# The first ticks of an attention phase: where the projection weights are loaded, which bank the first quad's second half uses, and when the masks are made

## The edit

The query and key weights become a tile of the whole kernel, and the feed-forward phase loads them behind its own weights. The first quad's second half is projected into bank 0 without waiting for SIDE; the engines that read it read bank 0. ScalarE's mask copies, VectorE's triangle and the waits for the four loads move from ahead of all ticks to tick 10 of the lead-in. No arithmetic changes.

```diff
-def ffn_phase(nc, XN, XT, P, ident, w1, b1, w2, b2_all):
+def ffn_phase(nc, XN, XT, P, ident, w1, b1, w2, b2_all, wqk, wqk_sb, wqk_loaded):
...
             for dst, src in ((b1_sb, b1), (b2_sb, b2_all.partition_broadcast(128))):
                 sync.dma_start(dst[:, :], src).then_inc(w2_loaded, 16)
+            sync.dma_start(wqk_sb[:, :, :], wqk).then_inc(wqk_loaded, 16)
...
+    def qk_bank(Q, half):
+        return 0 if (Q, half) == (0, 1) else 3
...
         def _(sync):
-            sync.dma_start(wqk_sb[:, :, :], wqk).then_inc(first_loaded, 16)
             sync.wait_ge(const_pool, 1)
...
         def _(pe):
-            pe.wait_ge(first_loaded, 16)
+            pe.wait_ge(wqk_loaded, 16)
...
             def project_qk(Q, half):
-                side_bank(SIDE_JOB["qk", (Q, half)])
+                if (Q, half) != (0, 1):
+                    side_bank(SIDE_JOB["qk", (Q, half)])
+                bank = qk_bank(Q, half)
...
-                    last = nc.tensor.matmul(P[:, SIDE, :], wqk_sb[:, k, i * 128:(i + 1) * 128],
+                    last = nc.tensor.matmul(P[:, bank, :], wqk_sb[:, k, i * 128:(i + 1) * 128],
                                             XT[:, k, here:here + CH], start=(k == 0), stop=(k == 1))
...
         def _(act):
-            act.wait_ge(loaded, 16 * 4)
-            nc.scalar.copy(mask[:, :, :], mask_in).then_inc(mask_ready, 1)
-            nc.scalar.copy(eye[:, :], ident[:, :]).then_inc(mask_ready, 1)
-            nc.scalar.copy(causal[:, CH - 128:CH], mask_in[:, 0, 0:128]).then_inc(mask_ready, 1)
-            act.wait_ge(mask_ready, 3)
-            act.wait_ge(const_dve, 5)
-            act.wait_ge(const_pool, 1)
+            act.wait_ge(const_dve, 4)
+
+            def make_masks():
+                act.wait_ge(loaded, 16 * 4)
+                nc.scalar.copy(mask[:, :, :], mask_in).then_inc(mask_ready, 1)
+                nc.scalar.copy(eye[:, :], ident[:, :]).then_inc(mask_ready, 1)
+                nc.scalar.copy(causal[:, CH - 128:CH], mask_in[:, 0, 0:128]).then_inc(mask_ready, 1)
+                act.wait_ge(mask_ready, 3)
+                act.wait_ge(const_dve, 5)
+                act.wait_ge(const_pool, 1)
...
             for b, l in ALL_TICKS:
                 T = b * TICKS + l
+                if (b, l) == (-1, 10):
+                    make_masks()
...
-            pool.wait_ge(const_dve, 5)
-            pool.wait_ge(loaded, 16 * 4)
...
+                if (b, l) == (-1, 10):
+                    pool.wait_ge(const_dve, 5)
+                    pool.wait_ge(loaded, 16 * 4)
...
-            dve.wait_ge(loaded, 16 * 4)
-            nc.vector.tensor_scalar(R.upper[:, :], mask_in[:, 0, 0:128], -1.0, None, ALU.is_lt).then_inc(R.const_ready, 1)
-            dve.wait_ge(R.const_ready, 2)
-            nc.vector.memset(spare[:, 3:4], 0.0).then_inc(const_dve, 1)
-            dve.wait_ge(const_dve, 5)
+            dve.wait_ge(const_dve, 4)
             dve.wait_ge(lns.half, 1)
-            dve.wait_ge(mask_ready, 3)
+
+            def make_upper():
+                dve.wait_ge(loaded, 16 * 4)
...
+                dve.wait_ge(mask_ready, 3)
...
+                if (b, l) == (-1, 10):
+                    make_upper()
```

More of the change, by code:

```diff
@@ L1352, in _, with attn_phase @@
                 ln_dve(nc, dve, ln, lns, c)
-def attn_phase(nc, XN, XT, P, ident, wqk, wv, wo, bo, masks, R, router_w, router_b, pads, slots):
+def attn_phase(nc, XN, XT, P, ident, wqk_sb, wqk_loaded, wv, wo, bo, masks, R, router_w, router_b, pads, slots):
     HD = 16
@@ L1479, in sem @@
             return ctx.enter_context(nc.semaphore(name))
-        wqk_sb = sb("a_wqk_sb", [128, 2, 4 * 128])
         wv_sb = sb("a_wv_sb", [128, 2, D])
@@ L1514, in attn_phase @@
         keys_raised = sem("a_keys_raised")
-        first_loaded = sem("a_first_loaded")
         side_ready = sem("a_side_ready")
@@ L1845, in high @@
                     act.wait_ge(parts_out, Q * PARTS_SENT)
-                nc.scalar.activation(parts[:, 0, half * CH:(half + 1) * CH], P[:, SIDE, :], ACT.Copy,
+                nc.scalar.activation(parts[:, 0, half * CH:(half + 1) * CH], P[:, qk_bank(Q, half), :], ACT.Copy,
                                      scale=scale[:, 0:1]).then_inc(hi_ready, 1)
@@ L2010, in _ @@
             nc.vector.memset(R.sel[:, :, :], 0.0).then_inc(R.count_ready, 1)
-            dve.wait_ge(loaded, 16 * 4)
-            nc.vector.tensor_scalar(R.upper[:, :], mask_in[:, 0, 0:128], -1.0, None, ALU.is_lt).then_inc(R.const_ready, 1)
-            dve.wait_ge(R.const_ready, 2)
-            nc.vector.memset(spare[:, 3:4], 0.0).then_inc(const_dve, 1)
-            dve.wait_ge(const_dve, 5)
-            dve.wait_ge(lns.half, 1)
-            dve.wait_ge(mask_ready, 3)
+            dve.wait_ge(const_dve, 4)
+            dve.wait_ge(lns.half, 1)
+            def make_upper():
+                dve.wait_ge(loaded, 16 * 4)
+                nc.vector.tensor_scalar(R.upper[:, :], mask_in[:, 0, 0:128], -1.0, None, ALU.is_lt).then_inc(R.const_ready, 1)
+                dve.wait_ge(R.const_ready, 2)
+                nc.vector.memset(spare[:, 3:4], 0.0).then_inc(const_dve, 1)
+                dve.wait_ge(const_dve, 5)
+                dve.wait_ge(mask_ready, 3)
             def remainder(Q, half):
@@ L2022, in remainder @@
                     dve.wait_ge(lo_ready, Q * 2 + half - 1)
-                nc.vector.scalar_tensor_tensor(rest[half][:, :], P[:, SIDE, :], scale[:, 0:1],
+                nc.vector.scalar_tensor_tensor(rest[half][:, :], P[:, qk_bank(Q, half), :], scale[:, 0:1],
                                                parts[:, 0, half * CH:(half + 1) * CH], ALU.mult,
@@ L2558, in block_kernel @@
         XT = ctx.enter_context(nc.sbuf_tensor("XT", [128, 2, TOK], FP32))
-        ffn_phase(nc, XN, XT, P, ident, T["f_w1"], T["f_b1"], T["f_w2"], T["f_b2"])
+        wqk_sb = ctx.enter_context(nc.sbuf_tensor("a_wqk_sb", [128, 2, 512], FP32))
+        wqk_loaded = ctx.enter_context(nc.semaphore("a_wqk_loaded"))
+        ffn_phase(nc, XN, XT, P, ident, T["f_w1"], T["f_b1"], T["f_w2"], T["f_b2"],
+                  T["a_wqk"], wqk_sb, wqk_loaded)
         R = Routing(lambda name, shape, dt=FP32: ctx.enter_context(nc.sbuf_tensor(name, shape, dt)),
                     lambda name: ctx.enter_context(nc.semaphore(name)))
-        attn_phase(nc, XN, XT, P, ident, T["a_wqk"], T["a_wv"], T["a_wo"], T["a_bo"], T["a_masks"],
+        attn_phase(nc, XN, XT, P, ident, wqk_sb, wqk_loaded, T["a_wv"], T["a_wo"], T["a_bo"], T["a_masks"],
                    R, T["e_rw"], T["e_rb"], T["e_pads"], slots)
```

## What the kernel has to compute

```python
q = proj(Wq) * scale          # scale = 1/sqrt(16)
k = proj(Wk)
v = proj(Wv)
# heads 0 to 7: causal mask; heads 8 to 15: causal and at most 64 tokens back
scores = jnp.einsum('bhsd,bhtd->bhst', qh, kh)
scores = jnp.where(mask, scores, NEG_INF)
w = jax.nn.softmax(scores, axis=-1)
return jnp.einsum('bhst,bhtd->bhsd', w, vh)
```

## Baseline

| what | value |
|---|---|
| median of 3 runs | 2397.83 us |
| profiled execution, its own time | 2399.49 us |
| its span in the profile | 2397.4 us |
| TensorE busy, share of the span | 1979.8 us, 83% |
| VectorE busy | 1574.2 us, 66% |
| ScalarE busy | 1179.9 us, 49% |
| GpSimd busy | 1329.9 us, 55% |
| mean granted TensorE clock | 0.921 of full speed |
| start of the attention phase | at 1261.1 us of the span |
| first score matmul | at 1296.31 us |

### Its profile

How to read it: one execution, slowest core, us unless ns; L and a number is a source line. 1 busy time by engine, 2 the same in 40 slices (tenths; PEclk the granted TensorE clock), 3 DMA queues, 4 the chain that set the end, 5 groups by cost and what they waited for, 6 DMA issues and landing times. The chain is left out here.

```text
span 2397.4 us, 29674 instructions
## 1 busy us (share of the span) xinstructions
PE 1979.8 (83%) x8682; PEld 1129.3 (47%) x8700; DVE 1574.2 (66%) x3332; ACT 1179.9 (49%) x1864; POOL 1329.9 (55%) x1222
## 2 busy tenths in 40 slices
PE   6887878796979787758975788988888859999993
PEld 2333333343334333227872244543545446888882
DVE  1988989898989898972563756565564522222485
ACT  4574838474656566327751355464552611333330
POOL 1888889797979888856741223223221167200475
PEclk9899999899999998898996799999999869999996
DMA  4323140404050504001004344424342036444573
GB/s 174 131 84 109 39 155 36 156 8 185 1 191 2 190 2 182 0 19 72 18 1 95 58 91 86 82 54 81 66 85 41 19 111 229 150 139 132 186 243 116
DMA packets 91611, 228.78 MB, mean 95 GB/s; under 512 B 20208, under 2 KB 37248, under 8 KB 82880
## 3 DMA queue, kind: packets, MB, share of 16 engines
q1 hardware_dynamic: 73216, 188.71, 24.2%
q0 software_dynamic: 13824, 37.77, 6.9%
q10 hardware_dynamic: 4416, 0.53, 0.2%
HBM read 152.11 MB, written 69.99 MB: 93 GB/s over the span
## 5 line engine op out<-in xcount | busy, mean ns | idle before, releaser
L925 POOL TENSOR_TENSOR m_dbu<-m_u,m_bc 128x512 f32<-128x512 f32 x512 | 637.1, 1274 | 4.5 <-POOL m_u L919 3.4
L704 PE MATMUL P<-m_g,ident 128*128 128x512 f32 x1024 | 521.8, 644 | 140.1 <-DVE m_g L1003 138.6
L831 ACT ACTIVATE P<-m_z,a_neg 128x512 f32<-128x512 f32 x512 | 336.3, 683 | 340.8 <-DVE m_g L1003 187.7
L704 PEld LDWEIGHTS P<-m_g,ident 128*128 128x128 f32 x1024 | 190.4, 199 | 445.3 <-DVE m_g L1003 254.5
L1828 ACT ACTIVATE a_pT<-P 128x512 f32<-128x512 f32 (+1 forms) x416 | 218.9, 561 | 205.6 <-PE P L1728 69.8
L1003 DVE TENSOR_TENSOR m_g<-P,m_bc 128x512 f32<-128x512 f32 x384 | 258.1, 672 | 12.2 <-PE P L704 12.2
L994 DVE TENSOR_TENSOR_SCAN P<-P,m_dbu 128x512 f32<-128x512 f32 x192 | 228.7, 1218 | 43.1 <-ACT P L831 27.3
L994 DVE TENSOR_TENSOR_SCAN P<-P,m_state,m_dbu 128x512 f32<-128x512 f32 x192 | 239.6, 1279 | 20.3 <-POOL m_dbu L925 13.0
L905 POOL TENSOR_TENSOR m_g<-m_h,m_bc 128x512 f32<-128x512 f32 x128 | 164.3, 1283 | 111.8 <-PE P L704 56.4
L2431 POOL DMA_INDIRECT e_late<-e_ys,r_index x96 | 97.4, 1014 | 213.5 <-DMA e_ys<-e_y 185.4
L2039 DVE CUSTOM_DVE_ANT_0 P<-P,a_causal 128x128 f32<-128x128 f32 (+3 forms) x256 | 124.3, 499 | 85.2 <-PE P L1690 83.6
(11 more groups left out here) (314 smaller groups left out, 3579.7 us busy)
## 6 DMA issues: line engine op xcount, KB each, us to landing
m_bc<-bc_scratch SPq DMA_DIRECT2D x64, 1024.0 KB, 6.8
e_xin<-e_xs SPq DMA_DIRECT2D x76, 256.0 KB, 2.9
e_ys<-e_y SPq DMA_DIRECT2D x76, 256.0 KB, 2.1
e_xs<-m_blank SPq DMA_DIRECT2D x8, 1600.0 KB, 13.7
a_scratch<-a_parts SPq DMA_DIRECT2D x16, 768.0 KB, 3.4
a_qs<-a_scratch SPq DMA_DIRECT2D x96, 128.0 KB, 5.0
a_ks<-a_scratch POOLq DMA_DIRECT2D x96, 128.0 KB, 5.2
e_wts<-in_e_w SPq DMA_DIRECT2D x16, 512.0 KB, 14.3
```

The costliest lines, as they stand in the source:

```text
L704: nc.tensor.matmul(P[:, Y[dt % 2], :], ident[:, :], g[:, r, :], start=(q == 0 and r == 0), stop=(q == 3 and r == 3)).then_inc(summed, 1)
L831: nc.scalar.activation(P[:, r, :], delta[half][:, dt, :], ACT.Exp, scale=a_neg[:, dt, q * 4 + r:q * 4 + r + 1]).then_inc(dA_ready, 1)
L925: nc.gpsimd.tensor_tensor(dbu[:, r, :], du[half][:, dt, :], bc[:, q * 4 + r, :], ALU.mult).then_inc(dbu_ready, 1)
```

## Expected

The prediction took a serial 35.2 us stretch at attention's start, with no engine full, as the bound. The send 8.2 us earlier, nearly all reaching the end, plus a few tenths, gave 2389.4 us, range 2385.5 to 2394.5.

## Timing with the edit

About level: a run takes 0.32% less time than it did.

The changed kernel takes 2394.23 us (median of 20 runs, 2383.25 to 2402.65), the kernel before 2400.69 us (median of 20, 2394.41 to 2409.53). The ratio is 0.9968 with a 95% interval of 0.9957 to 0.9980, which is 7.7 us less, 4.8 to 10.3. The profiled execution took 2396.25 us, its span is 2394.3 us and its mean granted clock 0.922.

A forecast was written before the change was run, and what follows sets the result against it.

The forecast's parts named there:

- the serial start: Attention's start to its first score matmuls, 35.2 us: each step waits for the one before; the send moves 8.2 us earlier.
- few tenths: In attention's start, a somewhat faster second projection (old price 3.78 us) adds a few tenths of a us to the gain.
- three waits: Attention's start: TensorE waits for projection weights until 1265.12, masks hold ScalarE, the second half shares the first one's bank.
- the early load: Feed-forward phase: the extra 512 KB queues behind that phase's weights; TensorE is busy 6.96 us with sums, so nothing is charged.
- The way to slower: First score ticks: half speed throughout makes them 43.5 us, 12.9 us more, kernel ending at 2402.3 us; chance of slower 0.04.
- nearly all of it reaches the end: Attention after the first send: every later tick hangs on those stacks, so nearly all of the 8.2 us reaches the end.

## Looking back

### Why the prediction was right, and where its sizes were off

**The main cause.** The kernel got faster because the first quad's projected queries and keys (its parts) leave for DRAM 9.0 us earlier and its first scores start 8.4 us earlier, in a stretch in which everything waits for them; that reaches the end. Over 20 runs each, the change was worth 7.7 us (4.8 to 10.3). Holding only that send back by 32.05 us in the changed kernel made it 35 us slower, with some 6 us either way: within that, the send's time reaches the end whole. A higher clock explains little of it: the mean granted clock was 0.923 over the 20 runs of the changed kernel and 0.922 over seven other runs of the kernel before, and a straight line through the 20 runs gives 1.4 us for a step of 0.001.

**Right: the serial start and its sum.** The prediction let TensorE project both halves from the opening of the phase, kept the 3.42 us of casts behind, and moved the send 8.2 us. TensorE did start with the phase, and from the second half's first cast to the send it took 3.4 us. The term that was mis-sized is the two projections: put at 3.43 + 3.78 = 7.2 us, they took 6.3 us back to back, so the send gained 9.0 us. The "few tenths" allowed for that were nearly a whole microsecond. The granted clock shows why: in the kernel before, TensorE stood still for 4.14 us between the halves and the second one ran at 0.50 of full speed (1.2 GHz) throughout; without that pause the clock was 0.50 for the first 5.3 us and 1.00 (2.4 GHz) for the rest, and the last two of the eight matmuls took 0.63 and 0.59 us instead of some 1.06. The trip of the parts through DRAM gave 0.7 us of it back in this pair (17.1 us from send to first scores, before 16.4); in a repeat of both kernels it took 16.7 us in either.

**What each part is worth.** The prediction named three waits and did not weigh them. Undone one at a time in the changed kernel, the masks ahead of the casts cost 5.8 us at the send, the load inside the phase 3.6 us, the shared bank 3.0 us, in one profile each. They overlap: together they were worth 9.0 us. That the masks would have hidden an earlier load alone, since ScalarE stood still for them until 9.8 us into the phase, is argued from the timeline; it was not run.

**Right: the early load is free.** The prediction charged nothing for loading the weights in the feed-forward phase. That phase took 186.5 us before and 186.5 us after; over eight profiles of all the kernels it took 185.1 to 186.7 us in the five with the early load and 186.5, 186.4 and 183.0 us in the three without. In the short one, the changed kernel with the load put back into attention, VectorE's pass over the first weight took 2.29 us instead of at least 4.00; why stays open, and as the kernel before shows the long time twice without the early load, nothing here lays the missing 3.5 us to that load.

**Right: the clock did not take the gain.** The way to slower was that TensorE would run the first 48.7 us of scores at half speed throughout. Their granted clock was 0.71 before and 0.71 after, with 30.7 and 30.4 us of TensorE.

**Right in the mean, not in one profile: nearly all of it reaches the end.** The two profiled spans differ by only 3.1 us; 7.1 us of the lead went between the fourteenth quad's send and the end of attention, where the granted clock was 0.84 in the changed kernel and 0.87 in the one before. Profiled once more, both kernels turned round there (228.4 us at 0.89 for the changed one, 234.1 us at 0.86 for the one before), so the loss belongs to the run. What sets the clock lower in one run than in another stays open. By the trace's clock records the longer of the first pair had 74.5 us at 1.2 GHz, the shorter 60.0 us: 14.5 us more at the lower level, 7.1 us longer. The Trainium skill (TensorE: Matmul & The Clock Gate, Terms) puts the loss at the time spent throttled times one minus the granted share, here a half. The first pair agrees with that; in the second, 16.2 us more at the lower level (67.5 against 51.3) went with 5.6 us, about a third, so there the rule gives too much.

**The level.** The forecast of 2389.4 us lies 4.8 us under the measured 2394.23, which is only 0.3 us inside the upper end of the stated range (2385.5 to 2394.5); that the time fell inside is in part luck. Of the 4.8 us, 2.9 us are the starting point: the kernel before had a median of 2397.83 us in the 3 runs that the forecast started from and 2400.69 us in 20. The rest, 2.0 us, is the gain: the two medians of 20 lie 6.5 us apart where 8.4 was forecast. The ratio of the runs puts the gain at 7.7 us, with 8.4 well inside its interval.

### What to carry to other kernels

At the start of a phase, write down for each engine what it waits for before the first result leaves, and move everything that the first result does not need behind it, constants and masks above all: here that order was the largest part (5.8 us at the send when it alone was undone). Waits that overlap have to go together, since each taken away alone can uncover the next. When a change is worth a few microseconds, compare the same marks of both traces, counted from the start of the phase, and repeat both profiles before explaining a difference late in the kernel. The Trainium skill (DMA: Bandwidth & Descriptors, Rules for kernel authors) advises to issue a DMA early and wait on its semaphore late. This case's traces agree: with the weights loaded a phase earlier TensorE started at the opening of the phase, with the load put back inside the phase 3.6 us into it.

### What was not expected of the hardware

Identical work moved with the granted clock by more than this change is worth. The Mamba phase, which no kernel here touches, took from 1070.6 to 1082.6 us in eight profiles, at granted clocks from 0.94 to 0.92. Over the 20 executions of the changed kernel the mean granted clock went from 0.915 to 0.928 and the time from 2402.65 us (at 0.917) to 2383.25 us (at 0.927).

A load of 4.6 KB that is waited for before the next is issued took 1.6 us (20 of them, 32.05 us).

VectorE's first pass over the feed-forward weight (128x2048) took 4.00 to 4.40 us in seven profiles, while GpSimd's first two splits of the tokens took some 2.3 and 3.6 us. In the eighth VectorE took 2.29 us and GpSimd 4.5 and 4.4 us, with the same instructions; why stays open.
